# Graph sum by gathers: row numbers released ahead of selections, packed span tables, and the upper halves of expert weights on ScalarE

## Chip, cores, metric

One core of a Trainium2 chip. The metric is the device time of one execution, in microseconds (us). Engines: TensorE (PE), VectorE (DVE), ScalarE (ACT), GpSimd (POOL), and SyncE (SP), which only issues DMAs and waits.

## What is computed

`x` has 6250 rows of 512. First a graph layer with 106250 edges (`dst` is sorted, self loops included), then a mixture of experts on every row:

```python
h = layernorm(x)
xw = h @ W.T
msgs = (dinv[row] * dinv[col])[:, None] * xw[row]     # one message for each edge
out = segment_sum(msgs, col, 6250) + b
x = x + gelu(batch_norm(out)) + h
y = layernorm(x)
x = x + sum_e combine[:, e] * mlp_e(y) + (mlp_s0(y) + mlp_s1(y)) / 2   # 16 experts, top 4; 2 shared
```

Each expert has two weights, 512x256 and 256x512. They are split into two f16 halves, an upper one (the scaled value rounded to f16) and a lower one (the rest).

## The kernel before

Rows are in 49 tiles of 128. The normalized rows go to a table `ytab` in HBM as two f16 halves. Then comes the **neighbour sum**, the stage that the change is about. The sorted edges are cut into chunks of 128 edges, two chunks make a pair, and a tile's pairs are found from tables that DVE computes (L689 to L721): for each tile the first pair `mid`, the end `hi`, an offset `off` into the running number of visits, the column `col` of the pair shared with the tile before, and `cnt`. There is a ring of 8 pairs (`PAIRS`).

For each visit of a pair four queues take part:

- DVE (`tile`, L744): waits until PE has consumed the ring slot (`s_consumed`), copies two columns of row numbers (L760), makes two 128x128 selections (L762: one where an edge's destination is that row of the tile), and raises `s_sel`. At a tile's start it loads four values from the tables into registers (L745 to L748) and makes the selections for the shared pair (L753). After a tile's pairs come the batch statistics of the tile two before (L768).
- POOL (L532 to L537): for each pair waits for `s_sel`, then issues two indirect DMAs, one for each chunk of 128 rows.
- SP (L392 to L395): for each pair waits for the gathers' landing and raises `s_landed`.
- PE (`gather_sum`, L1360): waits for `s_landed` and does four matmuls a pair (L1366), two chunks by two f16 halves, then raises `s_consumed`.

PE's order in the steady loop is written out:

```python
for j in range(2):
    gather_sum(2 * h + j + 1, (j + 1) % 2, limits)
    turn(2 * h + j)
    self_rows(2 * h + j + 1, (j + 1) % 2)
    if j == 0:
        limits = bounds(2 * h + 2)
    project(2 * h + j)
```

`turn` (L1388) transposes the scaled sum of a tile, `project` (L1395) multiplies it by `W`, `bounds` loads a tile's table values. ACT's `finish_tile(t)` (L1144) loads the tile's own rows, scales its sum (L1148), copies the transposed sum for PE (L1150), waits for the projection (`s_ht`), and evicts it (L1153).

The experts' weights are worked on during the same stage. In tiles 2 to 19 DVE takes their maxima. From tile 29 on, after `tile(e + 29)`, DVE's `weight_split(e)` makes the halves of expert e (L782 upper, L784 lower), for 18 experts. ACT's `tile_then_store(e)` calls `finish_tile(e + 28)`, waits for the halves (`s_wlo`), stores them and loads the weights of expert e+2.

Of the kernel before, what the change touches and what calls it, by code (L numbers as in the profile page):

```python
# [7 lines left out]
I32 = mybir.dt.int32  # L8
ALU = mybir.AluOpType
# [5 lines left out]
D = 512  # L15
KD = D // P
T = -(-N // P)
# [42 lines left out]
def gnn_ffn(nc, x, src_cols, dst_cols, dst_rows, w_t, b_cols, gamma_cols, beta_cols, gate_t, w1, b1_cols, w2, b2, out):  # L60
# [6 lines left out]
    with ExitStack() as ctx:  # L67
        def sb(name, shape, dt):
            return ctx.enter_context(nc.sbuf_tensor(name, shape, dt))
# [4 lines left out]
        def sem(name):  # L74
            return ctx.enter_context(nc.semaphore(name))
# [30 lines left out]
        def ring_slot(slot):  # L106
            return nc.s_assert_within(slot, 0, PAIRS - 1, skip_runtime_bounds_check_because="a remainder by PAIRS")

        rcol_i = sb("rcol_i", [T, 2], I32)
        tab = sb("tab", [1, 5, T], I32)  # L110
        tot = sb("tot", [1, 8], F32)
# [219 lines left out]
        s_dinv = sem("s_dinv")  # L331
        s_veps = sem("s_veps")
        s_rstd = sem("s_rstd")
# [10 lines left out]
        s_ytab = sem("s_ytab")  # L344
        s_sel = sem("s_sel")
        s_edge = sem("s_edge")
        s_gather = [sem(f"s_gather{k}") for k in range(RING // PACK)]
# [15 lines left out]
        def _(sp):  # L363
# [28 lines left out]
            with sp.Fori(0, groups) as g:  # L392
                for q in range(PAIRS):
                    sp.wait_ge(s_gather[q], g * 16 * PACK + 16 * PACK)
                    sp.sem_inc(s_landed, 1)  # L395
# [94 lines left out]
        def _(pool):  # L490
# [31 lines left out]
            pool.wait_ge(s_ssq, T)  # L522
            pool.tensor_scalar(veps[:, :], ssq[:, :], 1.0 / D, EPS, ALU.mult, ALU.add).then_inc(s_veps, 1)
            pool.wait_ge(s_veps, 1)
            pool.tensor_tensor(rstd[:, :], veps[:, :], mhalf[:, :], ALU.pow).then_inc(s_rstd, 1)
# [6 lines left out]
            with pool.Fori(0, groups) as g:  # L532
                for q in range(PAIRS):
                    pool.wait_ge(s_sel, CPAD + g * PAIRS + q + 1)
                    pool.sem_inc(s_go, 1)
                    for k in range(q * PACK, (q + 1) * PACK):
                        pool.indirect_dma_start(rows[:, k, :], None, ytab, bass.IndirectOffsetOnAxis(ap=idx[:, k:k + 1], axis=0)).then_inc(s_gather[q], 16)  # L537
# [86 lines left out]
        def _(dve):  # L624
            n = [0]

            def link(ins):
                n[0] += 1
                ins.then_inc(s_cdve, 1)
                dve.wait_ge(s_cdve, n[0])  # L630
# [77 lines left out]
            link(nc.vector.tensor_scalar(col, col, float(CPAD // PACK - 1), None, ALU.add))  # L708
            link(nc.vector.tensor_tensor(cnt, lo, off, ALU.add))
            link(nc.vector.tensor_scalar(tot[:, 1:2], tot[:, 0:1], float(PAIRS - 1), None, ALU.add))  # L710
# [3 lines left out]
            link(nc.vector.tensor_scalar(tot[:, 3:4], tot[:, 2:3], float(PAIRS), tot[:, 0:1], ALU.mult, ALU.subtract))  # L714
            link(nc.vector.tensor_tensor(hi[:, T - 1:T], hi[:, T - 1:T], tot[:, 3:4], ALU.add))
            link(nc.vector.tensor_copy(tab[:, 0, :], mid))
            link(nc.vector.tensor_copy(tab[:, 1, :], hi))
            link(nc.vector.tensor_copy(tab[:, 2, :], off))
            link(nc.vector.tensor_copy(tab[:, 3, :], col))
            link(nc.vector.tensor_copy(tab[:, 4, :], cnt))  # L720
            dve.sem_inc(s_tab, 1)  # L721
# [22 lines left out]
            def tile(t, stats):  # L744
                mid = dve.value_load(tab[0:1, 0, bass.ds(t, 1)], min_val=0, max_val=CPAD // PACK - 2)  # L745
                hi = dve.value_load(tab[0:1, 1, bass.ds(t, 1)], min_val=1, max_val=CPAD // PACK - 1)
                off = dve.value_load(tab[0:1, 2, bass.ds(t, 1)], min_val=0, max_val=T * CPAD + CPAD)
                col = dve.value_load(tab[0:1, 3, bass.ds(t, 1)], min_val=0, max_val=CPAD // PACK - 1)  # L748
                if stats:
                    dve.wait_ge(s_agg, t)  # L750
                par = bass.ds(dve.snap(t % 2), 1) if stats else slice(t % 2, t % 2 + 1)
                for q in range(PACK):
                    nc.vector.tensor_scalar(edge_sel[:, par, q, :], iota16[:, :].unsqueeze(1), tbase[:, bass.ds(t, 1)], dst_f[:, bass.ds(col * PACK + q, 1)],  # L753
                                            ALU.add, ALU.is_equal).then_inc(s_edge, 1)
                with dve.Fori(mid, hi) as c:
                    s = dve.snap(c + off)
                    slot = ring_slot(dve.snap(s % PAIRS))

                    dve.wait_ge(s_consumed, s + 2)
                    nc.vector.tensor_copy(idx[:, bass.ds(slot * PACK, PACK)], src_i[:, bass.ds(c * PACK, PACK)])  # L760
                    for q in range(PACK):
                        last = nc.vector.tensor_scalar(sel[:, bass.ds(slot * PACK + q, 1), :], iota16[:, :].unsqueeze(1), tbase[:, bass.ds(t, 1)],  # L762
                                                       dst_f[:, bass.ds(c * PACK + q, 1)], ALU.add, ALU.is_equal)
                    last.then_inc(s_sel, 1)
                if stats:
                    dve.wait_ge(s_hts, t - 1)
                    for m in range(KD):
                        nc.vector.bn_stats(hst[:, m, bass.ds(t - 2, 1), :], h_t[:, m, bass.ds((t - 2) * P, P)].unsqueeze(1)).then_inc(s_hst, 1)  # L768
# [5 lines left out]

            def weight_split(e, j, wait):
                dve.wait_ge(s_wraw[j], 16 * (e - j) + 32 + 16 * NE)
                if wait:
                    dve.wait_ge(s_wst[j], 8 * (e - j))
                for w in range(2):
                    hi = wspl[:, j, 2 * w * WL:(2 * w + 1) * WL]  # L780
                    lo = wspl[:, j, (2 * w + 1) * WL:(2 * w + 2) * WL]
                    nc.vector.tensor_scalar(hi, wraw[:, j, w, :], scl[:, w:w + 1], None, ALU.mult).then_inc(s_whi, 1)  # L782
                    dve.wait_ge(s_whi, 2 * e + w + 1)
                    last = nc.vector.scalar_tensor_tensor(lo, wraw[:, j, w, :], scl[:, w:w + 1], hi, ALU.mult, ALU.subtract)  # L784
                last.then_inc(s_wlo, 1)
# [28 lines left out]
            link(nc.vector.tensor_scalar(wex_s[:, 0:5], wex_i[:, 0:5], 23, None, ALU.logical_shift_left))  # L814
            for j in range(2):
                tile(j + SPLIT_FROM, True)
                weight_split(j, j, False)
            with dve.Fori(1, NE // 2) as i:
                for j in range(2):
                    tile(2 * i + j + SPLIT_FROM, True)  # L820
                    weight_split(2 * i + j, j, True)
            for t in range(SPLIT_FROM + NE, T):
# [275 lines left out]
        def _(act):  # L1098
# [65 lines left out]

            def tile_then_store(e, j):
                finish_tile(e + SPLIT_FROM - 1, j)
                act.wait_ge(s_wlo, e + 1)
                act.dma_start(wtab[bass.ds(e, 1)].rearrange("e p n -> p (e n)"), wspl[:, j, :]).then_inc(s_wst[j], 16)
                load_raw(e + 2, j)
# [11 lines left out]
            with act.Fori((MAX_FROM + NE + 2) // 2, (SPLIT_FROM - 1) // 2) as h:  # L1181
                for j in range(2):
                    finish_tile(2 * h + j, j)
            with act.Fori(0, NE // 2 - 1) as h:
                for j in range(2):
                    tile_then_store(2 * h + j, j)
            for e in range(NE - 2, NE):
                finish_tile(e + SPLIT_FROM - 1, e % 2)
                act.wait_ge(s_wlo, e + 1)
                act.dma_start(wtab[e], wspl[:, e % 2, :]).then_inc(s_wst[e % 2], 16)  # L1190
# [138 lines left out]
        def _(pe):  # L1329
# [24 lines left out]
            def bounds(t):  # L1354
                return (pe.value_load(tab[0:1, 0, bass.ds(t, 1)], min_val=0, max_val=CPAD // PACK - 2),
                        pe.value_load(tab[0:1, 1, bass.ds(t, 1)], min_val=1, max_val=CPAD // PACK - 1),
                        pe.value_load(tab[0:1, 2, bass.ds(t, 1)], min_val=0, max_val=T * CPAD + CPAD),
                        pe.value_load(tab[0:1, 4, bass.ds(t, 1)], min_val=0, max_val=T * CPAD + CPAD))

            def gather_sum(t, par, limits):  # L1360
                mid, hi, off, first = limits

# [8 lines left out]
                pe.wait_ge(s_edge, PACK * t + PACK)  # L1371
                pe.wait_ge(s_landed, first + 1)
                visit(ring_slot(pe.snap(first % PAIRS)), lambda q: edge_sel[:, par, q, :], True)
                with pe.Fori(mid, hi) as c:
# [262 lines left out]
```

## Time and profile before

| | us |
|---|---|
| Runs | 2621.43, 2630.23, 2632.84 |
| Median | 2630.23 |
| Profiled execution | 2636.81 |
| Its span | 2635.1 |
| PE busy | 2070.7 (79%) |
| DVE busy | 1558.0 (59%) |
| POOL busy | 1361.6 (52%) |
| ACT busy | 923.2 (35%) |

The span is the time from the first to the last instruction of the profiled execution. The neighbour sum lies between about 170 and 1285 us of it. The shares of busy time are means over stages, and a stage is read from its own windows and waits.

### The profile page before, as it was taken

The page shows a single profiled execution, that of the slowest core. Times are in us where ns is not written, and L with a number is a line of the kernel's source. Part 1 is how long each engine was busy: PE and PEld are TensorE (multiplying, and loading weights), DVE is VectorE, ACT ScalarE, POOL GpSimd, SP SyncE. Part 2 cuts the span into 40 slices and gives each one's busy share as a digit, 9 for nine tenths or more (in the row PEclk, how much of TensorE's full clock was granted, in tenths as well). Part 3 has the DMA queues.
Part 4 walks back from the last instruction along what each step waited for, and adds up shares of the span by engine and source line. Part 5 has one row for each costly group of instructions (what it writes and reads, how often), then busy time and mean ns, then how long its engine had stood idle before and what let it go on. Part 6 is the DMA issues. An engine that isn't in the chain of part 4 may idle for free.

```text
span 2635.1 us, 55080 instructions
## 1 busy us (share of the span) xinstructions
PE 2070.7 (79%) x13406; PEld 1374.5 (52%) x13407; DVE 1558.0 (59%) x3620; ACT 923.2 (35%) x1881; POOL 1361.6 (52%) x1534
## 2 busy tenths in 40 slices
PE   7426777777777676667699826999999999999897
PEld 7403334343433333333499524676767676666665
DVE  8964444443334444544488796656566666567777
ACT  7640111111111110111399423544545454444443
POOL 1237777777777777777333102333333333267676
PEclk9998887888898888888755557999999999999999
DMA  6177888887877888888466602665665656578887
GB/s 232 56 258 237 257 262 259 261 266 207 252 218 235 291 274 292 292 295 271 137 227 228 234 0 89 190 196 186 197 201 182 200 184 198 190 248 279 278 282 256
DMA packets 232658, 586.24 MB, mean 222 GB/s; under 512 B 30626, under 2 KB 49954, under 8 KB 228020
## 3 DMA queue, kind: packets, MB, share of 16 engines
q0 software_dynamic: 99840, 327.24, 40.8%
q1 hardware_dynamic: 66564, 134.66, 14.6%
q10 hardware_dynamic: 66224, 124.01, 13.2%
q8 instruction: 11, 0.18, 0.0%
q14 instruction: 19, 0.16, 0.0%
HBM read 450.52 MB, written 135.27 MB: 222 GB/s over the span
## 4 chain that ended last, share of the span: by engine, by line
PE 49%; DMA 14%; issue 13%; DVE 12%; POOL 8%; DVEq 3%; ACT 2%; POOLq 0%; SPq 0%; ACTq 0%
PE bank L1522 12%; PE bank L1540 11%; DMA arena<-ytab,idx 10%; PE bank L1366 7%; POOL arena L537 7%; PE bank L1509 4%; PE bank L1395 3%; PE bank L1456 3%; PE bank L1581 3%; DMA big<-xntab 3%; DVE big L1072 2%; DVE big L973 2%; PE bank L1336 2%; PE bank L1440 2%; PE bank L1448 1%
## 5 line engine op out<-in xcount | busy, mean ns | idle before, releaser
L537 POOL DMA_INDIRECT arena<-ytab,idx x832 | 813.1, 977 | 357.8 <-issue 190.4
L1366 PE MATMUL bank<-arena,sel 128*128 x1664 | 503.2, 448 | 232.2 <-SPq L395 216.6
L1366 PEld LDWEIGHTS bank<-arena,sel 128*128 x1664 | 178.5, 107 | 543.6 <-issue 454.9
L1522 PE MATMUL bank<-big 128*128 128x256 f16 (+1 forms) x3792 | 438.1, 274 | 13.8 <-issue 12.5
L1522 PEld LDWEIGHTS bank<-big 128*128 128x128 f16 x3792 | 370.2, 98 | 90.9 <-issue 19.8
L760 DVE COPY idx<-src_i x416 | 83.5, 201 | 528.3 <-PE bank L1366 459.0
L1540 PE MATMUL bank<-big 128*128 128x512 f16 x1296 | 297.4, 379 | 0.0
L585 POOL DMA_INDIRECT big<-xntab,idx x220 | 211.6, 962 | 124.5 <-POOL idx L581 89.1
L614 POOL DMA_INDIRECT arena<-btab,idx x196 | 211.8, 1081 | 94.3 <-issue 42.4
L1150 ACT ACTIVATE agg_ts<-bank 128x512 f32<-128x512 f32 x49 | 29.3, 597 | 651.4 <-PE bank L1388 651.4
L581 POOL COPY idx<-wraw 128x2 int32 (+1 forms) x110 | 20.2, 184 | 453.9 <-DVE big L997 320.0
L762 DVE TENSOR_SCALAR sel<-iota,tbase,dst_f 128x128 f16 x832 | 244.0, 342 | 0.0
L1277 ACT ACTIVATE big<-bank,b1c,wex_s 128x256 f32<-128x256 f32 x216 | 122.0, 565 | 327.7 <-PE bank L1522 327.7
L1395 PE MATMUL bank<-agg_ts,w_sb 128*128 128x128 f32 x1568 | 199.6, 289 | 38.7 <-issue 25.4
L1395 PEld LDWEIGHTS bank<-agg_ts,w_sb 128*128 128x128 f32 x1568 | 190.4, 202 | 63.7 <-ACT agg_ts L1150 32.7
L1007 DVE SCALAR_TENSOR_TENSOR big<-big,wex_s 128x256 f16<-128x256 f32 x216 | 104.7, 485 | 181.4 <-ACT big L1282 181.4
L1017 DVE SCALAR_TENSOR_TENSOR big<-bank,wex_s,arena 128x512 f32<-128x512 f32 x216 | 152.3, 747 | 85.0 <-PE bank L1540 85.0
L1540 PEld LDWEIGHTS bank<-big 128*128 128x128 f16 x1296 | 118.8, 98 | 131.0 <-DVE big L1007 26.8
L1509 PE MATMUL bank<-ident,big 128*128 128x128 f16 x2136 | 145.0, 222 | 43.4 <-DMA big<-xntab 25.2
L1072 DVE SCALAR_TENSOR_TENSOR big<-arena,wraw,big 128x512 f32<-128x512 f32 x196 | 147.8, 754 | 28.2 <-DMA arena<-btab,idx 12.1
L1509 PEld LDWEIGHTS bank<-ident,big 128*128 128x128 f16 x2136 | 132.3, 99 | 51.3 <-DMA big<-xntab 29.6
L1366 PE MATMUL bank<-arena,dst_i 128*128 x196 | 52.9, 394 | 115.2 <-SPq L395 89.0
(266 smaller groups left out, 2789.8 us busy)
## 6 DMA issues: line engine op xcount, KB each, us to landing
btab<-big ACTq DMA_DIRECT2D x108, 512.0 KB, 4.7
wraw<-in_w ACTq DMA_DIRECT2D x68, 512.0 KB, 7.4
wtab<-wspl ACTq DMA_DIRECT2D x18, 1024.0 KB, 6.0
big<-wtab SPq DMA_DIRECT2D x18, 1024.0 KB, 5.0
arena<-ytab,idx POOLq DMA_INDIRECT x832, 3.8
big<-in_x SPq DMA_DIRECT2D x7, 1792.0 KB, 18.7
ytab<-arena SPq DMA_DIRECT2D x49, 256.0 KB, 2.1
yself<-ytab ACTq DMA_DIRECT2D x49, 256.0 KB, 8.3
```

What stands on the lines that cost most here:

```text
L537: pool.indirect_dma_start(rows[:, k, :], None, ytab, bass.IndirectOffsetOnAxis(ap=idx[:, k:k + 1], axis=0)).then_inc(s_gather[q], 16)
L585: pool.indirect_dma_start(xg[:, j, q, :], None, xntab, bass.IndirectOffsetOnAxis(ap=idx2[:, j, q:q + 1], axis=0)).then_inc(s_xg[j][q], 16)
L614: pool.indirect_dma_start(yk[:, j, k, :], None, btab, bass.IndirectOffsetOnAxis(ap=idx4[:, j, k:k + 1], axis=0)).then_inc(s_yk[j], 16)
L762: last = nc.vector.tensor_scalar(sel[:, bass.ds(slot * PACK + q, 1), :], iota16[:, :].unsqueeze(1), tbase[:, bass.ds(t, 1)], dst_f[:, bass ...
L1017: nc.vector.scalar_tensor_tensor(y_s[:, j, q, :].unsqueeze(1), bank[4 + q][:, :].unsqueeze(1), unscale_2, b2r[:, bass.ds(e, 1), :], ALU.mu ...
L1072: V.scalar_tensor_tensor(acc[:, j, :], yk[:, j, k, :], wk[:, bass.ds(t, 1), k:k + 1].rearrange("p a k -> p (a k)"), acc[:, j, :], ALU.mult ...
L1277: nc.scalar.activation(g_s[:, m, :], bank[2 + m][:, 0:SB], ACT.Gelu, bias=b1c[:, bass.ds(e * KH + m, 1)], scale=unscale_1).then_inc(s_g, 1)
L1366: mm = nc.tensor.matmul(agg_b[par][:, :], weights(q), rows_flat[:, bass.ds(slot * (PACK * 2 * D) + (2 * q + part) * D, D)], start=(opens a ...
L1395: mm = nc.tensor.matmul(ht_ps[:, m, :], w_sb[:, k, m * P:(m + 1) * P], agg_ts[:, k, :], start=(k == 0), stop=(k == KD - 1))
L1509: mm = nc.tensor.transpose(dst[u][:, m, :], src[:, u * D + m * P:u * D + (m + 1) * P], ident16[:, :])
L1522: mm = nc.tensor.matmul(o, w1_parts[:, u, k, m * P:(m + 1) * P], x_hl[:, 0:nq, v, k, :], start=(k == 0 and u == 0 and v == 0), stop=(k == ...
L1540: mm = nc.tensor.matmul(bank[4 + q][:, :], v[:, m, q * P:(q + 1) * P], W2[:, u, m, :], start=(m == 0 and u == 0 and v is hh), stop=(m == K ...
```

## The change

1. A new semaphore `s_idx` is raised by the copy of row numbers. POOL's gathers wait for it and no longer for the selections.
2. SP waits for the selections (`s_sel`) before it waits for the landing of a pair, so `s_landed` still stands for both.
3. The tables hold two values in one number: `mid` and `hi`, `off` and `col`, `off` and whether the tile shares a pair. DVE and PE load two values instead of four and take them apart by divisions and remainders in registers. The table has three rows instead of five.
4. The upper halves of the weights are made by ACT, after `finish_tile(e + 28)` (`weight_high`). DVE makes the lower halves (`weight_low`).
5. `s_veps` is replaced by a count of `s_const`; a few loops are written with other bounds for it.

```diff
--- before.py
+++ after.py
@@ -106,8 +106,17 @@
+        PAIR_FIELD = 512
+        OFF_MAX = T * (CPAD // PACK) + CPAD
+        SPAN_MAX = (CPAD // PACK - 2) * PAIR_FIELD + CPAD // PACK - 1
+        assert CPAD // PACK <= PAIR_FIELD and OFF_MAX * PAIR_FIELD + PAIR_FIELD < 1 << 24
+        def span_of(eng, packed):
+            mid = nc.s_assert_within(eng.snap(packed // PAIR_FIELD), 0, CPAD // PACK - 2, skip_runtime_bounds_check_because="a packed pair number")
+            hi = nc.s_assert_within(eng.snap(packed % PAIR_FIELD), 0, CPAD // PACK - 1, skip_runtime_bounds_check_because="a packed pair number")
+            return mid, hi
+
         rcol_i = sb("rcol_i", [T, 2], I32)
-        tab = sb("tab", [1, 5, T], I32)
+        tab = sb("tab", [1, 3, T], I32)
         tot = sb("tot", [1, 8], F32)
@@ -391,6 +400,7 @@
                 for q in range(PAIRS):
+                    sp.wait_ge(s_sel, CPAD + g * PAIRS + q + 1)
                     sp.wait_ge(s_gather[q], g * 16 * PACK + 16 * PACK)
@@ -520,8 +530,8 @@
             pool.wait_ge(s_ssq, T)
-            pool.tensor_scalar(veps[:, :], ssq[:, :], 1.0 / D, EPS, ALU.mult, ALU.add).then_inc(s_veps, 1)
-            pool.wait_ge(s_veps, 1)
+            pool.tensor_scalar(veps[:, :], ssq[:, :], 1.0 / D, EPS, ALU.mult, ALU.add).then_inc(s_const, 1)
+            pool.wait_ge(s_const, 14)
             pool.tensor_tensor(rstd[:, :], veps[:, :], mhalf[:, :], ALU.pow).then_inc(s_rstd, 1)
@@ -531,7 +541,7 @@
                 for q in range(PAIRS):
-                    pool.wait_ge(s_sel, CPAD + g * PAIRS + q + 1)
+                    pool.wait_ge(s_idx, g * PAIRS + q + 1)
                     pool.sem_inc(s_go, 1)
@@ -706,18 +716,19 @@
             link(nc.vector.tensor_scalar(col, col, float(CPAD // PACK - 1), None, ALU.add))
-            link(nc.vector.tensor_tensor(cnt, lo, off, ALU.add))
...
             link(nc.vector.tensor_tensor(hi[:, T - 1:T], hi[:, T - 1:T], tot[:, 3:4], ALU.add))
+            link(nc.vector.scalar_tensor_tensor(mid, mid, float(PAIR_FIELD), hi, ALU.mult, ALU.add))
+            link(nc.vector.scalar_tensor_tensor(col, off, float(PAIR_FIELD), col, ALU.mult, ALU.add))
+            link(nc.vector.scalar_tensor_tensor(share, off, 2.0, share, ALU.mult, ALU.subtract))
+            link(nc.vector.tensor_scalar(share, share, 1.0, None, ALU.add))
             link(nc.vector.tensor_copy(tab[:, 0, :], mid))
-            link(nc.vector.tensor_copy(tab[:, 1, :], hi))
-            link(nc.vector.tensor_copy(tab[:, 2, :], off))
-            link(nc.vector.tensor_copy(tab[:, 3, :], col))
-            link(nc.vector.tensor_copy(tab[:, 4, :], cnt))
+            link(nc.vector.tensor_copy(tab[:, 1, :], col))
+            link(nc.vector.tensor_copy(tab[:, 2, :], share))
             dve.sem_inc(s_tab, 1)
@@ -742,10 +753,10 @@
             def tile(t, stats):
-                mid = dve.value_load(tab[0:1, 0, bass.ds(t, 1)], min_val=0, max_val=CPAD // PACK - 2)
-                hi = dve.value_load(tab[0:1, 1, bass.ds(t, 1)], min_val=1, max_val=CPAD // PACK - 1)
-                off = dve.value_load(tab[0:1, 2, bass.ds(t, 1)], min_val=0, max_val=T * CPAD + CPAD)
-                col = dve.value_load(tab[0:1, 3, bass.ds(t, 1)], min_val=0, max_val=CPAD // PACK - 1)
+                mid, hi = span_of(dve, dve.value_load(tab[0:1, 0, bass.ds(t, 1)], min_val=0, max_val=SPAN_MAX))
+                off_col = dve.value_load(tab[0:1, 1, bass.ds(t, 1)], min_val=0, max_val=OFF_MAX * PAIR_FIELD + PAIR_FIELD - 1)
+                off = dve.snap(off_col // PAIR_FIELD)
+                col = nc.s_assert_within(dve.snap(off_col % PAIR_FIELD), 0, CPAD // PACK - 1, skip_runtime_bounds_check_because="a packed pair number")
                 if stats:
@@ -757,7 +768,7 @@
                     dve.wait_ge(s_consumed, s + 2)
-                    nc.vector.tensor_copy(idx[:, bass.ds(slot * PACK, PACK)], src_i[:, bass.ds(c * PACK, PACK)])
+                    nc.vector.tensor_copy(idx[:, bass.ds(slot * PACK, PACK)], src_i[:, bass.ds(c * PACK, PACK)]).then_inc(s_idx, 1)
                     for q in range(PACK):
@@ -772,14 +783,10 @@
-            def weight_split(e, j, wait):
-                dve.wait_ge(s_wraw[j], 16 * (e - j) + 32 + 16 * NE)
-                if wait:
-                    dve.wait_ge(s_wst[j], 8 * (e - j))
+            def weight_low(e, j):
...
                     lo = wspl[:, j, (2 * w + 1) * WL:(2 * w + 2) * WL]
-                    nc.vector.tensor_scalar(hi, wraw[:, j, w, :], scl[:, w:w + 1], None, ALU.mult).then_inc(s_whi, 1)
                     dve.wait_ge(s_whi, 2 * e + w + 1)
@@ -812,13 +819,11 @@
             link(nc.vector.tensor_scalar(wex_s[:, 0:5], wex_i[:, 0:5], 23, None, ALU.logical_shift_left))
-            for j in range(2):
-                tile(j + SPLIT_FROM, True)
-                weight_split(j, j, False)
-            with dve.Fori(1, NE // 2) as i:
+            dve.sem_inc(s_wm, 1)
+            with dve.Fori(0, NE // 2) as i:
...
                     tile(2 * i + j + SPLIT_FROM, True)
-                    weight_split(2 * i + j, j, True)
+                    weight_low(2 * i + j, j)
             for t in range(SPLIT_FROM + NE, T):
@@ -1162,8 +1167,18 @@
-            def tile_then_store(e, j):
+            def weight_high(e, j, wait):
+                act.wait_ge(s_wraw[j], 16 * (e - j) + 32 + 16 * NE)
+                if wait:
+                    act.wait_ge(s_wst[j], 8 * (e - j))
+                else:
+                    act.wait_ge(s_wm, 2)
+                for w in range(2):
+                    nc.scalar.activation(wspl[:, j, 2 * w * WL:(2 * w + 1) * WL], wraw[:, j, w, :], ACT.Copy, scale=scl[:, w:w + 1]).then_inc(s_whi, 1)
+
+            def tile_then_store(e, j, wait):
                 finish_tile(e + SPLIT_FROM - 1, j)
+                weight_high(e, j, wait)
                 act.wait_ge(s_wlo, e + 1)
@@ -1181,11 +1196,14 @@
                     finish_tile(2 * h + j, j)
-            with act.Fori(0, NE // 2 - 1) as h:
+            for e in range(2):
+                tile_then_store(e, e, False)
+            with act.Fori(1, NE // 2 - 1) as h:
                 for j in range(2):
-                    tile_then_store(2 * h + j, j)
+                    tile_then_store(2 * h + j, j, True)
...
                 finish_tile(e + SPLIT_FROM - 1, e % 2)
+                weight_high(e, e % 2, True)
                 act.wait_ge(s_wlo, e + 1)
@@ -1352,13 +1370,13 @@
             def bounds(t):
-                return (pe.value_load(tab[0:1, 0, bass.ds(t, 1)], min_val=0, max_val=CPAD // PACK - 2),
-                        pe.value_load(tab[0:1, 1, bass.ds(t, 1)], min_val=1, max_val=CPAD // PACK - 1),
-                        pe.value_load(tab[0:1, 2, bass.ds(t, 1)], min_val=0, max_val=T * CPAD + CPAD),
-                        pe.value_load(tab[0:1, 4, bass.ds(t, 1)], min_val=0, max_val=T * CPAD + CPAD))
+                mid, hi = span_of(pe, pe.value_load(tab[0:1, 0, bass.ds(t, 1)], min_val=0, max_val=SPAN_MAX))
+                off_own = pe.value_load(tab[0:1, 2, bass.ds(t, 1)], min_val=0, max_val=2 * OFF_MAX + 1)
+                off = pe.snap(off_own // 2)
+                return mid, hi, off, pe.snap(mid + off + off_own % 2)
...
             def gather_sum(t, par, limits):
-                mid, hi, off, first = limits
+                mid, hi, off, upto = limits
@@ -1369,8 +1387,8 @@
                 pe.wait_ge(s_edge, PACK * t + PACK)
-                pe.wait_ge(s_landed, first + 1)
-                visit(ring_slot(pe.snap(first % PAIRS)), lambda q: edge_sel[:, par, q, :], True)
+                pe.wait_ge(s_landed, upto)
+                visit(ring_slot(pe.snap((upto + (PAIRS - 1)) % PAIRS)), lambda q: edge_sel[:, par, q, :], True)
                 with pe.Fori(mid, hi) as c:
```

ACT's queue, in the loop over experts. Before, behind the four evictions of a tile's projection (L1153):

```order
L1153 ACTIVATE big<-bank,bcol 128x128
L1167 REGISTER_ALU
L1168 ISA [waits s_wlo]
L1168 DMA wtab<-wspl 128x4096
L1157 ISA
L1157 DMA wraw<-in_w 128x4x256
L1158 DMA wraw<-in_w 128x2x512
```

After (L1158 are the evictions, L1183 the store, L1162 and L1163 the loads):

```order
L1158 ACTIVATE big<-bank,bcol 128x128
L1171 ISA
L1173 REGISTER_ALU [waits s_wraw0]
L1177 ACTIVATE wspl<-wraw,wex_s 128x1024 [waits s_wst0]
L1177 ACTIVATE wspl<-wraw,wex_s 128x1024
L1182 REGISTER_ALU
L1183 ISA [waits s_wlo]
L1183 DMA wtab<-wspl 128x4096
L1162 ISA
L1162 DMA wraw<-in_w 128x4x256
L1163 DMA wraw<-in_w 128x2x512
```

Two activations that write `wspl`, the buffer of the halves, stand between the evictions and the store.

DVE's queue at the same place, behind a tile's statistics. Before:

```order
L776 ISA
L778 REGISTER_ALU [waits s_wraw0]
L782 TENSOR_SCALAR wspl<-wraw,wex_s 128x1024 [waits s_wst0]
L783 ISA
L784 SCALAR_TENSOR_TENSOR wspl<-wraw,wex_s,wspl 128x1024 [waits s_whi]
L782 TENSOR_SCALAR wspl<-wraw,wex_s 128x1024
L783 REGISTER_ALU
L784 SCALAR_TENSOR_TENSOR wspl<-wraw,wex_s,wspl 128x1024 [waits s_whi]
L745 ISA
L745 TENSOR_LOAD tab
```

After:

```order
L779 BN_STATS hst<-big 128x6
L790 ISA
L791 SCALAR_TENSOR_TENSOR wspl<-wraw,wex_s,wspl 128x1024 [waits s_whi]
L790 REGISTER_ALU
L791 SCALAR_TENSOR_TENSOR wspl<-wraw,wex_s,wspl 128x1024 [waits s_whi]
L756 ISA
L756 TENSOR_LOAD tab
L756 ISA x2
L757 ISA
L757 TENSOR_LOAD tab
L757 ISA x2
```

The upper halves (TENSOR_SCALAR) are gone, and each lower half waits for `s_whi`, which ACT now raises. The rows behind it are the next tile's table loads.

POOL's queue, at the start of the loop of gathers. Before:

```order
L532 UNCONDITIONAL_BRANCH [waits s_ytab]
L532 ISA
L537 DMA arena<-ytab,idx 128x1024 [waits s_sel]
L537 DMA arena<-ytab,idx 128x1024
L534 REGISTER_ALU
```

After:

```order
L542 UNCONDITIONAL_BRANCH [waits s_ytab]
L542 ISA
L547 DMA arena<-ytab,idx 128x1024 [waits s_idx]
L547 DMA arena<-ytab,idx 128x1024
L544 REGISTER_ALU
```

The first gather of each pair waits for `s_idx` in place of `s_sel`.

## Rows read from the trace of the kernel before

**Rows 1.** Page, the costliest groups: two groups of the neighbour sum

```profile
L537 POOL DMA_INDIRECT arena<-ytab,idx x832 | 813.1, 977 | 357.8 <-issue 190.4
...
L760 DVE COPY idx<-src_i x416 | 83.5, 201 | 528.3 <-PE bank L1366 459.0
```

**Rows 2.** Windows, 820 to 1245 us: length, engines' busy time, granted clock, DMA

```profile
820.00:1245.00 425.00, 292.68 (x1368) 152.90 (x1368) 207.58 (x639) 43.48 (x108) 314.26 (x307) 0.86 0.85 282
```

**Rows 3.** Line L537 over the whole execution: durations in ns, landing in us

```profile
L537 POOL DMA_INDIRECT arena<-ytab,idx x832: 943/949/1721, 169.5 to 1277.0; - x167
...
DMA to landing us min/median/max: 3.2/3.8/8.8
```

**Rows 4.** Timeline, 895 to 931 us: start, length, engine, line, operation, idle time before

```profile
897.51 1.87 PE L1366 MATMUL bank<-arena,sel 128*128 x4 [5.41 <-SPq L395]
...
906.23 3.84 PE L1395 MATMUL bank<-agg_ts,w_sb 128*128 128x128 f32 x32 [0.26 <-ACT agg_ts L1150]
...
910.20 0.89 ACT L1153 ACTIVATE big<-bank,bcol 128x128 f32 x3 [4.03 <-PE bank L1395]
...
910.96 0.38 ACT L1153 ACTIVATE big<-bank,bcol 128x128 f32 x1
...
916.85 0.76 DVE L782 TENSOR_SCALAR wspl<-wraw,wex_s 128x1024 f16<-128x1024 f32 x1
...
920.06 1.68 POOL L537 DMA_INDIRECT arena<-ytab,idx  x1 [0.30 <-issue]
...
922.72 0.54 DVE L753 TENSOR_SCALAR dst_i<-iota,tbase,dst_f 128x128 f16<-128x128 f16 x2 [1.80 <-issue]
...
923.50 0.56 DVE L762 TENSOR_SCALAR sel<-iota,tbase,dst_f 128x128 f16 x2
...
924.86 0.94 POOL L537 DMA_INDIRECT arena<-ytab,idx  x1 [1.87 <-DVE sel L762]
...
926.79 1.02 PE L1366 MATMUL bank<-arena,sel 128*128 x4 [0.25 <-SPq L395]
...
930.77 5.46 PE L1395 MATMUL bank<-agg_ts,w_sb 128*128 128x128 f32 x32 [2.08 <-issue]
```

**Rows 5.** Waits of POOL, in 190:820, in 820:1245 and in 1245:1290

```profile
POOL arena L537 <- DVE sel L762: 56.5, 121, 3.2
...
POOL arena L537 <- DVE sel L762: 41.1, 78, 3.1
...
POOL arena L537 <- DVE sel L762: 5.8, 3, 5.2
```

**Rows 6.** Chain, 163 to 168 us: start, length, what (DVEq is DVE's sequencer)

```profile
164.04 0.71 DVEq L745
...
166.79 0.18 DVEq L748
```

**Rows 7.** Chain, 925 to 929 us

```profile
925.23 0.29 issue
...
928.89 1.87 issue
```

**Rows 8.** Groups of DVE in 60:140, one cast of the tables

```profile
L716 DVE CAST tab<-hst 1x49 int32<-1x49 f32 x1 | 0.2, 177 | 0.0
```

**Rows 9.** Groups of ACT by form, whole execution

```profile
L1315 ACT ACTIVATE big<-big,wex_s 128x256 f16<-128x256 f32 x96 | 48.8, 509 | 3.1
...
L1315 ACT ACTIVATE big<-big,wex_s 128x128 f16<-128x128 f32 x4 | 1.6, 403 | 0.1
...
L1239 ACT ACTIVATE big<-big 128x784 f32<-128x784 f32 x1 | 0.9, 856 | 8.6 <-DVE big L893 8.6
```

**Rows 10.** Line L784 over the whole execution

```profile
L784 DVE SCALAR_TENSOR_TENSOR wspl<-wraw,wex_s,wspl x36: 1283/1284/1287, 822.4 to 1227.1; 128x1024 f16<-128x1024 f32 x36
```

**Rows 11.** Timeline of PE, 836 to 838 and 1257 to 1260 us

```profile
837.28 0.93 PE L1395 MATMUL bank<-agg_ts,w_sb 128*128 128x128 f32 x6 [0.83 <-ACT agg_ts L1150]
...
1258.95 1.27 PE L1395 MATMUL bank<-agg_ts,w_sb 128*128 128x128 f32 x9 [0.69 <-ACT agg_ts L1150]
```

More of the change, by code:

```diff
@@ L331, in gnn_ffn @@
         s_dinv = sem("s_dinv")
-        s_veps = sem("s_veps")
         s_rstd = sem("s_rstd")
@@ L345, in gnn_ffn @@
         s_sel = sem("s_sel")
+        s_idx = sem("s_idx")
         s_edge = sem("s_edge")
```

## Prediction

> **What bounds the kernel now.** I read the page's costly groups first, then the neighbour sum by windows, its waits, its timeline and pieces of the chain. The stage has 832 gathers, 813.1 us busy on POOL, for 416 pairs of chunks [rows 1]. From 820 to 1245 us no compute engine is full: PE is busy 292.68 of 425 us, DVE 207.58, ACT 43.48; POOL shows 314.26 for 307 gathers [rows 2]. What closes POOL's gap is in the timeline: a gather takes 0.95 us, and the idle time before the next is 0.30 even where nothing is late [rows 3, 4]. So a gather costs 1.25 us, a pair 2.5, and 832 x 1.25 = 1040 us of the 1107.5 between the first start (169.5) and the last (1277.0) [rows 3]. **POOL's queue sets the pace**: what lets POOL run dry lengthens the kernel, and what happens while it runs is free.
>
> How often does it run dry now? Its idle time ended by selections is 56.5 us over 121 gathers up to 820 us, 41.1 over 78 up to 1245, 5.8 over 3 after that [rows 5]. Each includes the usual 0.30: 56.5 - 36.3 = 20.2, 41.1 - 23.4 = 17.7, 5.8 - 0.9 = 4.9, together 43 us. That is the most that earlier row numbers can win. Beside the weights' halves on DVE, a gather can also take 1.68 us [rows 4].
>
> **The change, part by part.** *POOL's wait moves ahead of two selections.* When POOL is dry it starts 0.80 us after they end: they begin at 923.50 and last 0.56, the gather begins at 924.86 [rows 4]. The copy of row numbers ends as they begin, so the same reaction gives 924.3: 0.55 us saved for each dry spell. This spell is 1.87 - 0.30 = 1.57 us; 20.2 us before 820 are some 13 such, 13 x 0.55 = 7 us. The selections were never the long part; DVE's lateness is. *SP's wait* stands ahead of a landing. A gather lands 3.8 us after its issue [rows 3], the selections end 0.6 after the copy, so they are first, and this wait costs nothing. Without that cover it would cost what the first edit saves.
>
> *The tables.* DVE's four loads ahead of the first tile run from 164.04 to 166.97, 2.9 us or 0.73 each, on the chain [rows 6]. Two loads, with a division and a remainder each, save some 1.3 us there, and part of it where a dry spell follows a tile's start: 4 us in all. PE's loads shrink in the same way: every second projection starts 1.87 us after ACT's copy [rows 7], of which 0.9 should remain. Making the tables takes one small operation more, 0.18 us [rows 8]. Merging the semaphore of one POOL operation into another costs nothing: POOL waits for its own result at the same place. With the start's own 0.55 and the end's dry spell I take **13 us won outside the weight stretch**, ends 0 and 25 (20.2 + 4.9).
>
> *ACT's upper halves* are the large part. In DVE's queue stand: selections of tile e+29, statistics, halves of expert e. Before, nothing there waits for ACT: the halves begin at 916.85, while the next projection starts at 930.77 [rows 4]. ACT's queue is: finish tile e+28, then (new) upper halves of expert e. Finishing e+28 ends with a wait for its projection, and PE's order is: sum of tile e+29, turn of e+28, own rows, projection of e+28. **So the upper halves of expert e now exist only after PE has summed every pair of tile e+29 and projected e+28; DVE waits for them, and behind that wait stand the row numbers of tile e+30.** POOL has nothing to gather. The ring of 8 pairs can't help, since all of tile e+29 must be consumed first. There are 18 experts, so 18 drains.
>
> One drained tile, from a projection's start to the next:
> - projection 3.84 us, or 5.46 at the lower clock [rows 4]; mixed, 4.2;
> - ACT's eviction: 906.23 + 3.84 = 910.07, ended at 910.96 + 0.38 = 911.34 [rows 4]: 1.27;
> - ACT's two copies of 128x1024. The nearest form (column scale, f32 to f16) takes 403 ns at 128 columns, 509 at 256 [rows 9], 0.83 ns a column: 509 + 768 x 0.83 = 1.14 us. Lower end 856 at 784 columns plus 240 x 0.83 = 1.06, upper end 4 x 0.509 = 2.04 [rows 9]. The first lower half (1.28 [rows 10]) covers the second copy: 1.14 + 0.1 + 1.28 + 0.1 + 1.28 = 3.9;
> - to the next edge selections 1.80 idle now [rows 4], with four loads partly behind the last 1.28; with two I take 0.9 (ends 0.3 and 1.8). Edge selections 0.54, row numbers 0.25 with their gap, POOL's reaction 0.80 [rows 4]: 2.5;
> - gathers: 416 pairs over 49 tiles [rows 1] are 8.5, so 17 gathers, 16 steps of 1.25: 20.0;
> - landing 3.8 [rows 3], then 0.3 to PE [rows 7]: 4.1;
> - the last four matmuls 1.02 or 1.87 [rows 4]: 1.3; turn and ACT's copy, 927.81 to 928.89 [rows 4, 7], 1.1, in half the tiles 0.9 for loads, and 0.2 for slower turns: 1.75.
>
> Sum: 4.2 + 1.27 + 3.9 + 2.5 + 20.0 + 4.1 + 1.3 + 1.75 = **39.0 us**. Today 18 tiles lie between the projections at 837.28 and 1258.95 [rows 11], 23.4 each with dry spells and long gathers in them. 15.6 x 18 = **281 us lost**, less 13: +268. The profiled execution took 2636.8 us, so 2905; the median shown is 6.6 us lower, so 2898, and I forecast **2895**. The stages behind only move.
>
> Ends of the sum: full clock (-0.4 - 0.3 - 0.2), copies of 1.06, 0.3 idle, the least landing of 3.2 [rows 3] give 37 a tile, 2860 us. All of PE's work at 1.2 GHz adds 1.3 + 0.6 + 0.4 to the 39.0, 2.3 x 18 = 41 us: 2938. Copies of 2.04 instead would add 0.9 + 0.8 = 1.7, 30 us.
>
> **Rival: the clock stays low.** After 5.41 us of waiting, four matmuls take 1.87 us, and 1.02 in a dense stretch [rows 4]: 1.2 and 2.4 GHz. In a drained tile PE has nothing to do for 1.27 + 3.9 + 2.5 + 3.8 = 11.5 us, then 1.0 to 1.9 us of work in each 2.5. If every last visit, turn and projection runs slow, the time is 2938. For it speaks the projection of 5.46 after a gap of 2.08 us; against it, that 9 us after the slow visits at 897.51 a projection took 3.84 [rows 4]. The Trainium skill, "TensorE: Matmul & The Clock Gate", section "Why this matters for your kernels", has it as a rule: a loop that waits for a DMA between its matmuls runs them cold. By that rule alone the time would be this rival's; the rows bear it out in part.
>
> **Rival on the other side: the wait is covered.** ACT reaches the upper halves before DVE has finished the statistics. Then DVE only loses two operations of 0.76 us a tile, the dry spells shrink in the weight stretch too (17.7 / 1.57 = 11 of them, 6 us), and of the long gathers (0.73 us a tile, 13 us) half goes: 2630 - 13 - 6 - 7 = 2604. It decides at the point where ACT's eviction of tile e+28 ends ahead of DVE's statistics of e+29; now DVE is at the halves at 916.85 and that eviction follows 936.2 [rows 4], 20 us behind, and the queues' order forbids the rest. It holds only if I misread which projection ACT waits for. On the long gathers, the Trainium skill, "SBUF — State Buffer", section "SBUF: two separate sides", says that DVE in its two-port mode locks GpSimd out while it writes descriptors; if the upper halves alone are in that mode, all 13 us go, and this rival ends at 2598. The 1.68 us gather runs beside a lower half, which speaks for less.
>
> **Rival: the drain is partly absorbed.** If POOL still had gathers queued, the wait would cost only the difference, say 8 us a tile: 2630 - 13 + 144 = 2761. But PE waits for the last pair of e+29, so no queue can be left.
>
> **How the numbers follow.** Full drain at a mixed clock 0.80, with the low clock 0.14, absorbed 0.02, covered 0.03, something else 0.01. The likeliest's own range is 2860 to 2930; taking in the second, with its ends, the range is **2855 to 2945**. A measurement of this kernel can tell about 0.5%, 13 us. Faster: 0.03, the covered case. Same: 0.01. Slower: 0.96.
>
> **What would show it.** 832 gathers of 0.95 us, the last at about 1545 instead of 1277. 18 idle times of POOL of 15 to 18 us ended by DVE's row numbers, and 18 waits of DVE of some 20 us for ACT's upper halves, which take 1.1 us each. The granted clock of the stretch falls below 0.86 [rows 2]. In the stretch before it a tile gets faster by less than 0.6 us. I am wrong if DVE's lower halves don't wait for ACT, if POOL idles for less than 10 us there, or if the time is under 2800 us.

## Result and profile after

The changed kernel takes 2877.2 us (median of 6 runs, 2870.8 to 2882.8), the kernel before 2631.1 in the same runs: ratio 1.0936, 95% interval 1.0918 to 1.0954. The loss is 246 us. 2895 was forecast.

The page's groups of the same lines as in [rows 1]; L547 is now POOL's gather, L771 the copy of row numbers, L791 the lower halves:

```profile
L547 POOL DMA_INDIRECT arena<-ytab,idx x832 | 787.0, 946 | 625.7 <-DVE idx L771 414.3
...
L771 DVE COPY idx<-src_i x416 | 76.2, 183 | 481.9 <-PE bank L1384 372.7
...
L791 DVE SCALAR_TENSOR_TENSOR wspl<-wraw,wex_s,wspl 128x1024 f16<-128x1024 f32 x36 | 44.7, 1282 | 373.6 <-ACT wspl L1177 373.6
```

The gathers' busy time fell by 26 us, but POOL's idle time ahead of them rose from 357.8 to 625.7, and it is now the row numbers on DVE that end most of it. Busy and idle time together are 241.8 us more than in [rows 1], and the two profiled executions (2878.2 and 2636.8 us) differ by 241.4, so the whole loss stands on this line. On DVE, 373.6 us of waiting stand ahead of the lower halves, and ACT's copies end them.

Windows of the stage's first part and of the stretch with the weights, as in [rows 2] (length, busy PE, weight loads, DVE, ACT, POOL, granted clock, DMA):

```profile
168.00:820.00 652.00, 476.23 (x2247) 249.09 (x2247) 267.66 (x984) 71.61 (x176) 482.64 (x510) 0.87 0.80 250
820.00:1520.00 700.00, 366.27 (x1425) 176.43 (x1425) 193.56 (x633) 81.23 (x148) 304.66 (x323) 0.70 0.56 178
```

In the second window POOL is busy 304.66 of 700 us, where it was 314.26 of 425 [rows 2].

The waits from 820 us to the end of the stage (engine, what, released by: us in total, times, longest):

```profile
DVE wspl L791 <- ACT wspl L1177: 373.6, 18, 23.2
POOL arena L547 <- DVE idx L771: 323.2, 40, 18.7
...
PE bank L1384 <- DVE dst_i L764: 112.2, 18, 6.4
```

Eighteen waits of DVE for ACT's upper halves, up to 23.2 us. Behind them POOL is dry, and PE too, whose first matmuls of a tile now wait for the edge selections of that tile.

The timeline of one drain (the stretch in which POOL, and then PE, run out of work), from the last gather of a tile to the first of the next:

```profile
959.28 0.95 POOL L547 DMA_INDIRECT arena<-ytab,idx  x1 [0.30 <-issue]
...
963.28 1.86 PE L1384 MATMUL bank<-arena,sel 128*128 x4 [1.56 <-SPq L405]
...
964.93 1.06 PE L1406 MATMUL bank<-ident,agg_s 128*128 128x128 f32 x4
...
966.68 5.01 PE L1413 MATMUL bank<-agg_ts,w_sb 128*128 128x128 f32 x32
971.82 1.14 ACT L1158 ACTIVATE big<-bank,bcol 128x128 f32 x4 [5.19 <-PE bank L1413]
972.83 2.20 ACT L1177 ACTIVATE wspl<-wraw,wex_s 128x1024 f16<-128x1024 f32 x2
974.03 2.48 DVE L791 SCALAR_TENSOR_TENSOR wspl<-wraw,wex_s,wspl 128x1024 f16<-128x1024 f32 x2 [22.11 <-ACT wspl L1177]
...
976.77 0.54 DVE L764 TENSOR_SCALAR dst_i<-iota,tbase,dst_f 128x128 f16<-128x128 f16 x2 [0.26 <-issue]
...
977.61 0.17 DVE L771 COPY idx<-src_i  x1 [0.31 <-issue]
...
978.59 0.94 POOL L547 DMA_INDIRECT arena<-ytab,idx  x1 [18.36 <-DVE idx L771]
```

The last gather begins at 959.28; PE uses its rows from 963.28 on, turns (transposes) the sum of the tile before, projects it from 966.68 to 971.69, ACT evicts until 972.96 and makes the upper halves, DVE the lower ones by 976.51; then come edge selections and row numbers, and POOL begins again at 978.59, after 18.36 us without work.

Two projections give the time of a drained tile, against [rows 11]. Each row covers only the matmuls of a stretch of one or two microseconds, so only its start is read:

```profile
812.89 1.27 PE L1413 MATMUL bank<-agg_ts,w_sb 128*128 128x128 f32 x9 [0.22 <-ACT agg_ts L1155]
...
1503.66 0.60 PE L1413 MATMUL bank<-agg_ts,w_sb 128*128 128x128 f32 x3 [0.69 <-ACT agg_ts L1155]
```

(1503.66 - 812.89) / 18 = 38.4 us a tile, where 23.4 stood before.

### The profile page after: what moved, and what is told of

The parts are those of the page before. It is cut to its first block, busy times and chain, and to the rows that moved or that the text cites. A ratio compares the mean times of both kernels' runs of the same rounds, so it can differ in the third digit from the quotient of the medians.

```text
span 2876.4 us, 54724 instructions
## 1 busy us (share of the span) xinstructions
PE 2128.0 (74%) x13406; PEld 1375.6 (48%) x13407; DVE 1532.0 (53%) x3585; ACT 960.2 (33%) x1917; POOL 1333.2 (46%) x1534
## 4 chain that ended last, share of the span: by engine, by line
PE 46%; DMA 15%; issue 13%; DVE 10%; POOL 8%; DVEq 4%; ACT 3%; POOLq 0%; ACTq 0%; SPq 0%; PEldq 0%
DMA arena<-ytab,idx 11%; PE bank L1540 10%; PE bank L1558 10%; PE bank L1384 7%; POOL arena L547 6%; PE bank L1413 5%; PE bank L1527 4%; PE bank L1474 3%; DVE big L978 2%; PE bank L1599 2%; DMA arena<-btab,idx 2%; PE bank L1354 2%; PE bank L1458 2%; DVE big L1077 2%; DMA big<-xntab 1%
## 5 line engine op out<-in xcount | busy, mean ns | idle before, releaser
L547 POOL DMA_INDIRECT arena<-ytab,idx x832 | 787.0, 946 | 625.7 <-DVE idx L771 414.3
L1384 PE MATMUL bank<-arena,sel 128*128 x1664 | 543.4, 475 | 369.2 <-SPq L405 359.0
L1384 PEld LDWEIGHTS bank<-arena,sel 128*128 x1664 | 186.1, 112 | 720.0 <-issue 649.4
L771 DVE COPY idx<-src_i x416 | 76.2, 183 | 481.9 <-PE bank L1384 372.7
L791 DVE SCALAR_TENSOR_TENSOR wspl<-wraw,wex_s,wspl 128x1024 f16<-128x1024 f32 x36 | 44.7, 1282 | 373.6 <-ACT wspl L1177 373.6
L1384 PE MATMUL bank<-arena,dst_i 128*128 x196 | 67.1, 478 | 189.9 <-DVE dst_i L764 112.2
L1413 PEld LDWEIGHTS bank<-agg_ts,w_sb 128*128 128x128 f32 x1568 | 183.3, 196 | 38.9 <-ACT agg_ts L1155 38.9
L1413 PE MATMUL bank<-agg_ts,w_sb 128*128 128x128 f32 x1568 | 192.6, 282 | 11.5 <-ACT agg_ts L1155 11.3
L1077 DVE SCALAR_TENSOR_TENSOR big<-arena,wraw,big 128x512 f32<-128x512 f32 x196 | 147.8, 754 | 39.8 <-DMA arena<-btab,idx 23.4
```

What stands on the lines that cost most here:

```text
L1077: V.scalar_tensor_tensor(acc[:, j, :], yk[:, j, k, :], wk[:, bass.ds(t, 1), k:k + 1].rearrange("p a k -> p (a k)"), acc[:, j, :], ALU.mult ...
L1384: mm = nc.tensor.matmul(agg_b[par][:, :], weights(q), rows_flat[:, bass.ds(slot * (PACK * 2 * D) + (2 * q + part) * D, D)], start=(opens a ...
L1413: mm = nc.tensor.matmul(ht_ps[:, m, :], w_sb[:, k, m * P:(m + 1) * P], agg_ts[:, k, :], start=(k == 0), stop=(k == KD - 1))
```

## Experiments

Each is compared with the kernel before on the same chip (medians 2629.8, 2631.5 and 2626.8 us in the three groups of runs). The claim to be tested is that the loss is a drain forced by an order across three queues (ACT, PE and DVE), and not the price of any operation.

**1. The change without ACT's part** (`no_act`). The halves go back to DVE:

```diff
-                    weight_low(2 * i + j, j)
+                    weight_split(2 * i + j, j, True)
...
-                weight_high(e, j, wait)
```

> The change without ACT's part: DVE makes both halves as before. Drain theory: nothing waits for ACT, the whole loss is gone. POOL's dry spells, 43 us in all before, shrink: all of the 20 us up to 820, 4 of the 5 at the end, and 6 to 14 of the 17.7 in the weight stretch, so 2590 to 2603 us, with no idle time of POOL over 5 us after the first gather. The long gathers beside the halves stay (38 over 1.05 us). Rival (the packed tables or the split waits carry part of the loss): over 2631 us.

Measured: 2596.5 us (2594.6 to 2600.0), ratio 0.9876 (0.9859 to 0.9893). So ACT's part loses 281 us on top of the others (2877.2 - 2596.5), and the others together win 33 us. After the first gather no idle time of POOL's gathers is over 3.9 us, 33 gathers last over 1.05 us, where 38 were expected.

**2. ACT's part alone** (`act_only`), on the kernel before, with four table loads and gathers behind the selections:

```diff
-                    weight_split(2 * i + j, j, True)
+                    weight_low(2 * i + j, j)
...
+                weight_high(e, j, wait)
```

> The kernel before with ACT's part alone. Drain theory: 18 drains as in the changed kernel, each longer by 0.55 us (selections) and by 1.3 (DVE's two more loads) and half of 0.9 (PE's): 38.5 + 2.3 = 40.8 us a tile, so 2631 + 18 x 17.4 = 2944 us (2920 to 2960). Rival (the loss comes from the parts acting together, the drain being covered by itself): under 2850.

Measured: 2938.3 us, ratio 1.1172 (1.1153 to 1.119), 309 us lost, inside the range for the drain. By itself this part costs 62 us more than the change as a whole shows: the other parts win 61 us where the tiles are drained (2938.3 - 2877.2), and 33 where they are not (experiment 1). As I read it, nothing covers the time that they save in a drained tile; no run follows it term by term.

**3. One wait, no copies** (`wait_only`). DVE makes both halves, but behind ACT's eviction:

```diff
             def weight_split(e, j, wait):
+                dve.wait_ge(s_hts, e + SPLIT_FROM)
                 dve.wait_ge(s_wraw[j], 16 * (e - j) + 32 + 16 * NE)
```

> The kernel before, with one wait added on DVE: ahead of the halves of expert e it waits until ACT has evicted tile e+28. DVE makes both halves. Drain theory: the wait alone costs what ACT's part costs, within 10 us: a tile has 4.1 us for four halves in place of 3.9, so 2930 to 2960 us. Rival (the time of ACT's copies is the loss): close to 2631.

Measured: 2954.6 us, ratio 1.1233 (1.1214 to 1.1251), 325 us lost. Its waits, with the same columns:

```profile
DVE wspl L783 <- ACT big L1154: 396.8, 18, 23.3
POOL arena L537 <- DVE sel L762: 392.1, 69, 21.4
```

ACT does no weight here at all, and the picture is the same: 18 waits of DVE, now for the eviction, and POOL dry behind them. The cause is the place of the wait. With ACT's copies in that place (experiment 2) the kernel is 16 us faster than with DVE's own two operations, where some 4 were expected.

**4. The upper halves one place earlier** (`early`). ACT makes them before it finishes the tile:

```diff
             def tile_then_store(e, j, wait):
-                finish_tile(e + SPLIT_FROM - 1, j)
                 weight_high(e, j, wait)
+                finish_tile(e + SPLIT_FROM - 1, j)
```

The same is done for the last two experts.

> The changed kernel with ACT's upper halves of expert e moved ahead of finishing tile e+28. They then wait for the projection of e+27 alone, some 15 us before DVE wants them. Drain theory: no drain, 2575 to 2595 us, and no long gathers from the upper halves. Rival (ACT's 2.2 us a tile or the DVE-ACT hand-over cost by themselves, wherever they stand): a loss of 18 x 2.3 = 41 us or more stays, over 2630.

Measured: 2588.1 us (2585.3 to 2591.3), ratio 0.9841 (0.9826 to 0.9857). It beats the kernel before by 42 us, the change by 289, and the version without ACT's part by 8 (their runs don't overlap). DVE's waits from 780 to 1230 us:

```profile
DVE idx L771 <- PE bank L1384: 195.9, 79, 13.4
...
DVE wspl L791 <- ACT wspl L1177: 4.7, 7, 1.3
```

The same instructions on the same engines: seven waits of up to 1.3 us where there had been 18 of up to 23.2. The rival, that the hand-over costs by itself wherever it stands, is out. One step of the expectation missed: not 15 us but 1.2 to 4.4 lie between ACT's first copy for an expert and DVE's first lower half, since ACT, ahead of that copy, still evicts a tile, stores the halves of the expert before and issues two loads. The early place is just early enough.

**5. Half of the drains** (`half_late`). The early place for odd experts only:

```diff
+                if j:
+                    weight_high(e, j, wait)
                 finish_tile(e + SPLIT_FROM - 1, j)
-                weight_high(e, j, wait)
+                if not j:
+                    weight_high(e, j, wait)
```

> The changed kernel with the early place of ACT's upper halves for every second expert: 9 drains in place of 18. Drain theory, each drain paid by itself: halfway between the early version (2588) and the change (2877), 2733 us, within 15. Rival (a drain that follows an undrained tile is partly absorbed by what POOL has queued, so few cost less in all): under 2700.

Measured: 2745.1 us, ratio 1.0426 (1.0409 to 1.0442), 12 above the middle and inside the 15 given. 9 drains cost (2745.1 - 2588.1) / 9 = 17.4 us each, 18 cost (2877.2 - 2588.1) / 18 = 16.1 each. Nothing is absorbed where full tiles lie between; a single drain is a little dearer.

**6. The gathers' and SP's waits alone** (`gather_only`; it keeps the merged semaphore of part 5, as experiments 7 and 8 do):

```diff
+                    sp.wait_ge(s_sel, CPAD + g * PAIRS + q + 1)
...
-                    pool.wait_ge(s_sel, CPAD + g * PAIRS + q + 1)
+                    pool.wait_ge(s_idx, g * PAIRS + q + 1)
```

> The kernel before with the gathers' wait on row numbers and SP's added wait alone. If a dry spell of POOL loses the 0.55 us of the selections and nothing else, about 29 spells give 16 us, less where one was shorter: 2611 to 2620 us. If the spells go away as a whole by this edit alone: 2595 to 2600.

Measured: 2620.7 us, ratio 0.9959 (0.9945 to 0.9973): 11 us won, just outside the 2611 to 2620 us that I gave. The dry spells don't go away by this edit alone.

**7. The packed tables alone** (`tables_only`): the change without the edits of experiment 6 and without ACT's part.

> The kernel before with the packed tables alone. Two fewer loads of 0.73 us on DVE at a tile's start, 1.3 us net, against the 14 spells of the weight stretch and the 15 ahead of it, where at most half follow a tile's start: 2610 to 2625 us. If the loads carry all of the gain of both edits: 2595 to 2600.

Measured: 2601.0 us, ratio 0.9885 (0.9871 to 0.99): 30 us won, more than I expected (2610 to 2625 us), and 1 us above the range for which the loads carry all of it. The gains of experiments 6 and 7 don't add up: 11 and 30, but 33 together in experiment 1.

**8. Whose loads?** The table holds both forms. In `tables_dve` PE reads four plain values, in `tables_pe` DVE does:

```diff
-                mid, hi = span_of(pe, pe.value_load(tab[0:1, 0, bass.ds(t, 1)], min_val=0, max_val=SPAN_MAX))
...
+                return (pe.value_load(tab[0:1, 3, bass.ds(t, 1)], min_val=0, max_val=CPAD // PACK - 2),
```

> Packed tables with DVE loading two values and PE still four (the table keeps both forms, five small operations more at the start, about 1 us). If DVE's late row numbers carry the tables' 30 us gain: 2600 to 2608 us. If PE's do: 2622 to 2632.

> The same with PE loading two values and DVE still four. If PE's loads matter (they delay every second projection and first visit, and with it the slots that DVE waits for): 2600 to 2615 us. If only DVE's do: 2628 to 2634.

Measured: `tables_dve` 2618.8 us, ratio 0.9967 (0.9954 to 0.9979), between the two ranges that I gave; `tables_pe` 2612.1, ratio 0.9944 (0.9926 to 0.9962), inside the range for PE's loads. Both carry some five small operations more at the start. PE's loads were worth more than DVE's, 15 against 8 us, and neither all of it. PE's projections in 190:820 show how (busy, mean ns, then idle time before them), first in the kernel before, then with PE's loads packed, then with DVE's:

```profile
L1395 PE MATMUL bank<-agg_ts,w_sb 128*128 128x128 f32 x896 | 115.8, 291 | 22.9 <-issue 17.6 <-ACT agg_ts L1150 5.2
```

```profile
L1407 PE MATMUL bank<-agg_ts,w_sb 128*128 128x128 f32 x896 | 109.2, 281 | 8.0 <-ACT agg_ts L1162 8.0
```

```profile
L1407 PE MATMUL bank<-agg_ts,w_sb 128*128 128x128 f32 x896 | 116.1, 292 | 25.9 <-issue 22.1 <-ACT agg_ts L1162 3.7
```

With four loads on PE the projections wait 17.6 us for "issue"; with two that part is gone as a whole. `tables_dve` keeps it.

**9. The early version with POOL behind the selections again** (`early_no_gather`):

```diff
-                    pool.wait_ge(s_idx, g * PAIRS + q + 1)
+                    pool.wait_ge(s_sel, CPAD + g * PAIRS + q + 1)
```

> The early version with POOL waiting for the selections again: what the gathers' wait is worth when the other parts stand. If each part takes its own share of a spell, some 20 spells by 0.55: 2595 to 2602 us. If row numbers come early enough by the other parts: within 3 us of 2588.

Measured: 2589.2 us (2586.9 to 2594.0), ratio 0.9836 (0.9823 to 0.9848), against 2588.1. Once the other parts stand, the gathers' earlier start wins nothing that can be measured.

## Why the prediction was right, and where not

- **What bounds the stage.** POOL's queue: borne out. Its gathers keep their pace of 0.95 + 0.30 us where nothing is late, and busy and idle time on their line grew by the 241 us by which the two profiled executions differ.
- **The drain.** The order of queues was read rightly, and experiments 1 to 4 show it from four sides. 18 waits of DVE were forecast at some 20 us; 23.2 was the longest, 20.8 the mean. POOL's 18 idle times were forecast at 15 to 18 us and were 16.2 to 18.7, of which 0.30 is usual.
- **The size of a drained tile.** 39.0 forecast, 38.4 measured. Terms by the drain shown: ACT's copy 1.14 forecast, 1.16 measured (line L1177 below); the eviction's end to the end of the lower halves 3.9, was 976.51 - 972.96 = 3.55, as ACT's first copy begins 0.13 ahead of the eviction's end and the two lower halves run without a gap; from there to the gather 2.5, was 2.08, since DVE's two loads hide behind the lower halves and leave 0.26 us idle, not 0.9; from the last gather's start to PE 4.1, was 4.0. This drain is nevertheless a dear one, 40.5 us from its projection to the next (966.68 to 1007.14), since its projection ran 5.01 us; the 18 of them took 3.84 to 5.01 us, 4.05 in the mean, where 4.2 was put in. The loss over 18 tiles is 18 x (38.4 - 23.4) = 269 us, where 281 was forecast.
- **The gain elsewhere was mis-sized**: 13 us forecast, 24 measured. The projection that opens the first drained tile starts at 812.89 instead of 837.28, 24.4 us sooner. 269 - 24 = 245 us stand at the end of the drained tiles; the two profiled executions differ by 241, so some 3 us are won behind them, and the medians by 246. A tile ahead of the drains got faster by about 0.8 us, where under 0.6 was forecast, and the last gather starts at 1518.7, where about 1545 was. After the first gather, none of POOL's up to 820 us has an idle time over 0.36 us any more, where I let most of each dry spell stand. The term that failed is the tables, 4 us: I put PE's loads into the sum only inside a drained tile, and there left 0.9 of the 1.87 us, while experiments 7 and 8 show 30 us for the tables alone, and more of it on PE than on DVE. I take it, without a run that follows it step by step, that a late projection puts off PE's next pairs, with them the slots that DVE waits for, and so the row numbers. The waits' edit was put at 7 us ahead of 820, and won 11 in all when alone.
- **The clock.** A mixed level was taken. The granted clock of the weight stretch is 0.70 against 0.86 [rows 2], and the projection in the drain shown took 5.01 us, others 3.84. The rival at the low clock throughout was not met, and neither was the full clock. So the rule of the Trainium skill ("TensorE: Matmul & The Clock Gate", "Why this matters for your kernels") holds in its direction; by it alone the time would have been 61 us too high.
- **The covered rival** was put at 2604 us. The change is not it, but experiment 4 builds it, and it gives 2588; the mis-sized tables are the likely part of the difference. "Half of the long gathers go" was right in number: over 1.05 us there are 33 in experiment 1 and 17 in experiment 4. It was right in part by luck, as the last section shows.
- **The partly absorbed rival** is refuted by experiment 5.

## To carry over

Where work moves to another engine, write down behind what it stands on its new queue, and what stands behind the instruction that waits for it. In this kernel a copy of 1.2 us cost 16 us because it stood behind an event that needed everything queued on the waiting side, and one call's place mended it. Price a load into registers on every queue that makes it, also on those that are not the bound: the loads on PE were the better half of the tables' gain. Measure edits together as well as alone: the gathers' earlier start was worth 11 us alone and nothing that can be measured in the early version.

## What the hardware showed that I had not expected

A gather that begins while DVE works on a weight half ends some 0.8 us after that operation ends, and this holds for both kinds of half. In the kernel before, the gather at 920.06 lasts 1.68 us [rows 4], to 921.74. More rows of its timeline are the lower half which that gather meets, and an upper half with a gather that begins under it:

```profile
919.63 1.28 DVE L784 SCALAR_TENSOR_TENSOR wspl<-wraw,wex_s,wspl 128x1024 f16<-128x1024 f32 x1
...
1082.35 0.73 DVE L782 TENSOR_SCALAR wspl<-wraw,wex_s 128x1024 f16<-128x1024 f32 x1
1082.44 1.47 POOL L537 DMA_INDIRECT arena<-ytab,idx  x1 [0.30 <-issue]
```

The lower half ends at 920.91, 0.83 us ahead of 921.74; the upper half ends at 1083.08, its gather at 1083.91, again 0.83 later. In the early version, with only lower halves left on DVE:

```profile
911.08 2.47 DVE L791 SCALAR_TENSOR_TENSOR wspl<-wraw,wex_s,wspl 128x1024 f16<-128x1024 f32 x2
911.14 2.02 POOL L547 DMA_INDIRECT arena<-ytab,idx  x1 [0.30 <-issue]
...
913.47 0.95 POOL L547 DMA_INDIRECT arena<-ytab,idx  x1 [0.30 <-issue]
```

The two lower halves last 2.47 us; the gather that begins with them lasts 2.02, to 913.16: 0.8 us past the end of the first, 912.36 by the operation's 1.28 us. So the 1.68 us gathers belong to the lower halves, which stay on DVE. Of the 33 long gathers of experiment 1 one is the stage's first, 23 begin under a lower half, and 9 under an upper half or the statistics just ahead of one. In experiment 4 those 9 are gone, and the lower halves have 16 instead of 23: they now run without a gap, and one gather of a tile is caught at most, where it was up to two. In all, the gathers of over 1 us take 21 us more than 0.95 each in experiment 1 and 10 in experiment 4. The difference is close to the 8 us between the two kernels, though no run separates it.

The Trainium skill, "SBUF — State Buffer", section "SBUF: two separate sides", names both cases: DVE in a two-port mode, and DVE with two inputs in SBUF against a GpSimd operation that reads SBUF. The traces agree in that other work of DVE hardly touches a gather. In the kernel before, one beside selections took 0.94 us (at 924.86 in [rows 4]) and none that began under them over 0.99, and none took over 0.96 under the maxima of the weights (128x1024 f32, 1.20 us each, one input). That the port is the cause is the page's statement, not shown here.

ACT's copies, in the changed kernel and in the early version (durations in ns, least, median, longest):

```profile
L1177 ACT ACTIVATE wspl<-wraw,wex_s x36: 1155/1161/1163, 817.8 to 1473.2; 128x1024 f16<-128x1024 f32 x36
```

```profile
L1177 ACT ACTIVATE wspl<-wraw,wex_s x36: 1132/1148/1165, 795.5 to 1177.1; 128x1024 f16<-128x1024 f32 x36
```

They take the same time in the drained tiles, where POOL is idle, and where POOL gathers beside them, so slower copies on ACT are no part of the loss.
